# Attention steps of a macaron block: both first groups of probability transposes behind the first scores

### What does this kernel compute?

```
q  = rmsnorm(x @ Wq_a) @ Wq_b        # 32 heads, 128 plain + 64 rotary features
kv = rmsnorm(x @ Wkv_a[:, :64]) @ Wkv_b
scores = q . k * scale, causal mask
probs  = softmax(scores)
out    = (probs @ v) @ Wo
```

### What does the change do?

On TensorE a step had the order scores 0, turn 0, scores 1, turn 1, scores 2, output product, turn 2. It now has scores 0, turn 0, turn 1, scores 1, scores 2, output product, turn 2. On ScalarE the exponentials of the third score group now stand ahead of the copy of the third turn.

```diff
                 for u in STEPS:
-                    for n in range(3):
-                        if u < UNITS:
-                            scores(u, n)
-                        if n == 2 and out_of(u) is not None:
-                            out_product(out_of(u))
-                        turn_probs(u - 2, n)
+                    if u < UNITS:
+                        scores(u, 0)
+                    turn_probs(u - 2, 0)
+                    turn_probs(u - 2, 1)
+                    if u < UNITS:
+                        scores(u, 1)
+                        scores(u, 2)
+                    if out_of(u) is not None:
+                        out_product(out_of(u))
+                    turn_probs(u - 2, 2)
                     for work, i in fills(u):
                         if work in work_of:
                             work_of[work](i)
...
                     probs_turned(u - 2, 1)
                     if u < UNITS:
                         exponentials(u, 1)
+                        exponentials(u, 2)
                     probs_turned(u - 2, 2)
-                    if u < UNITS:
-                        exponentials(u, 2)
```

### What did one profiled run look like?

How to read it: one execution, slowest core, us unless ns; L and a number is a source line. 1 busy time by engine, 2 the same in 40 slices (tenths; PEclk the granted TensorE clock), 3 DMA queues, 4 the chain that set the end, 5 groups by cost and what they waited for, 6 DMA issues and landing times.

```text
span 880.5 us, 13287 instructions
## 1 busy us (share of the span) xinstructions
PE 867.1 (98%) x4731; PEld 698.3 (79%) x4731; DVE 547.5 (62%) x1469; ACT 474.5 (54%) x1196; POOL 238.8 (27%) x286
## 2 busy tenths in 40 slices
PE   8999999999999999999999999999999999999998
PEld 7788888888876878787777778787877788888886
DVE  7877563444788777777777777777776821232222
ACT  4333222345689887878788878887876201010010
POOL 3002132140325443544344434534340130000000
PEclk9999999999999999999999999999999999999999
DMA  9984411100201011101110111010016910000001
GB/s 318 353 352 188 170 31 51 57 1 0 75 8 58 33 50 48 49 1 50 49 48 1 48 49 48 18 33 28 28 65 257 420 48 0 1 35 15 1 0 48
DMA packets 17938, 69.00 MB, mean 78 GB/s; under 512 B 2128, under 2 KB 4336, under 8 KB 15056
## 3 DMA queue, kind: packets, MB, share of 16 engines
q1 hardware_dynamic: 17360, 67.08, 20.6%
q10 hardware_dynamic: 512, 1.07, 0.4%
HBM read 48.74 MB, written 19.40 MB: 77 GB/s over the span
## 4 chain that ended last, share of the span: by engine, by line
PE 91%; DVE 5%; ACT 1%; issue 1%; DMA 1%; POOL 0%; SPq 0%; ACTq 0%; POOLq 0%
PE bank L683 26%; PE bank L696 13%; PE bank L916 13%; PE bank L988 9%; PE bank L961 8%; PE bank L940 7%; PE bank L851 2%; PE bank L871 2%; PE bank L873 2%; PE bank L872 2%; PE bank L875 2%; PE bank L874 2%; PE bank L750 1%; PE bank L840 1%; DVE PR L1733 1%; DVE stat L1475 1%
## 5 line engine op out<-in xcount | busy, mean ns | idle before, releaser
L683 PE MATMUL bank<-XT,W 128*128 128x512 f32 x1040 | 247.4, 391 | 1.1 <-ACT XT L1137 0.8
L683 PEld LDWEIGHTS bank<-XT,W 128*128 128x128 f32 x1040 | 193.6, 188 | 41.8 <-issue 1.0
L1302 ACT ACTIVATE PR<-PR,low 128x512 f32<-128x512 f32 (+3 forms) x256 | 143.2, 561 | 52.7 <-DVE low L1733 51.9
L562 POOL TENSOR_TENSOR QF<-QF,SB 64x512 f32<-64x512 f32 x64 | 82.2, 1284 | 222.5 <-DVE SB L1717 220.0
L1733 DVE CUSTOM_DVE_ANT_0 PR<-bank,mask 128x512 f32<-128x512 f32 (+3 forms) x256 | 114.8, 484 | 17.1 <-PE bank L916 16.5
L1172 ACT ACTIVATE S<-bank 128x512 f32<-128x512 f32 x40 | 23.9, 598 | 168.1 <-PE bank L683 168.1
L696 PE MATMUL bank<-W,HH 128*128 128x512 f32 x352 | 109.6, 392 | 1.4 <-issue 1.4
L1558 DVE TENSOR_TENSOR H<-bank,S 128x512 f32<-128x512 f32 x40 | 27.6, 689 | 131.9 <-PE bank L683 131.7
L1313 ACT COPY PT<-bank 128x512 f32<-128x512 f32 (+1 forms) x192 | 96.5, 506 | 23.5 <-PE bank L940 22.7
L940 PE MATMUL bank<-ident,PR 128*128 128x128 f32 x640 | 102.0, 275 | 1.3 <-DVE PR L1744 1.3
L988 PE MATMUL bank<-WVO,OT 128*128 128x512 f32 x384 | 98.6, 394 | 0.0
(11 more groups left out here) (153 smaller groups left out, 1242.7 us busy)
## 6 DMA issues: line engine op xcount, KB each, us to landing
w_scratch<-W SPq DMA_DIRECT2D x11, 1536.0 KB, 7.2
W<-w_scratch SPq DMA_DIRECT2D x11, 1536.0 KB, 10.2
PV<-in_pair_v SPq DMA_DIRECT2D x16, 576.0 KB, 3.8
WF<-in_ffn_w SPq DMA_DIRECT2D x10, 768.0 KB, 13.8
PQ<-in_pair_q SPq DMA_DIRECT2D x16, 448.0 KB, 4.5
WF<-in_lora_j SPq DMA_DIRECT2D x10, 144.0 KB, 12.5
xres<-in_x SPq DMA_DIRECT2D x4, 256.0 KB, 5.4
xres<-in_x SPq DMA_DIRECT2D x1, 1024.0 KB, 15.4
```

Source lines behind the costliest of these rows:

```text
L562: nc.gpsimd.tensor_tensor(QF[r, h, :], QF[r, h, :], SB2[r, :], ALU.add).then_inc(s_qadd, 1)
L683: mm = pe.matmul(b[:], W[slot(j, n)][:, 2 * i + w, k * P:(k + 1) * P], XT[:, x, k, :], start=((k, w, x) == order[0]), stop=((k, w, x) == o ...
L1302: nc.scalar.activation(PR[u % 4][:, i:i + N], PR[u % 4][:, i:i + N], ACT.Exp, bias=low[:, u % 4, q:q + 1], scale=-1.0, accum_out=sums[:, u ...
```

### How long did it take before?

| | before |
|---|---|
| time, median of 3 runs | 882.72 us |
| profiled execution: its own time | 882.26 us |
| profiled execution: span | 880.5 us |
| TensorE busy (PE) | 867.1 us, 98% |
| VectorE busy (DVE) | 547.5 us, 62% |
| ScalarE busy (ACT) | 474.5 us, 54% |
| GpSimd busy (POOL) | 238.8 us, 27% |
| granted TensorE clock | 1.00 throughout |

### Did it help?

Run time stayed within half a per cent, up by 0.38%.

The changed kernel took 886.0 us (median of 6 runs, 885.86 to 886.18) against 882.79 us before (882.49 to 882.90) in the same session: a ratio of 1.0038, 95% interval 1.0027 to 1.0049. It is slower by 3.2 us.

A forecast was written before the change was run, and what follows sets the result against it. TensorE was taken to bound the attention steps. Of 2.8 to 4.4 us from one fee less in 55 steps, about half, 2 us, was taken, against 0.3 us allowed for the last steps: 881.0 us, range 878.6 to 883.2.

The forecast's parts named there:

- TensorE sets the pace: Attention steps: TensorE busy all 100.00 us between 500 and 600 us, so the change pays only if matmuls follow more closely.
- a fee of 0.05 to 0.08 us for the way back from transposes to scores: First score matmuls behind transposes: one fee less in each of 55 steps gives 2.8 to 4.4 us; about half taken.
- a weight load or a transpose recorded late: Score matmuls behind transposes: the fee may be only this; merged groups of eight pay it again and nothing is gained.
- spare time of VectorE takes up the shifted scores: Second and third score groups: VectorE gets input about 0.4 us later or earlier, which its free time absorbs.
- The tight last steps: Last steps without queries: third turn's copy behind an exponential waiting for VectorE, next second turn sooner; 0.3 us allowed.
- The strongest way to slower: Most steps: second turn waits for the last third turn's copy, 0.05 us each, 2.8 us, 885.5 us; any slower result 0.09.

### Why was the prediction wrong?

The prediction was 881.0 us with 878.6 to 883.2; the kernel took 886.0 us.

**The main cause.** The loss has two parts of about 1.6 us each. First, TensorE's new order takes about 0.03 us more in every step, 1.64 us from step 10 to 61, though TensorE waits for no other engine longer than before there: with TensorE's order changed alone the kernel took 884.8 us against 882.6. What each step lost is a cheap boundary, from 128-wide score matmuls to transposes, where two weight loads take 196 ns and not the 222 of the new order. Second, ScalarE's new order puts the copy of the third turn behind an exponential, and in the last steps the second turn waits for it: step 62 lost 0.61 us and step 64 lost 1.02 us.

**That TensorE sets the pace, and only the closeness of its matmuls counts: right.** It was busy for all of 100.00 us between 500 and 600 us before and after.

**The step that failed: a fee of 0.05 to 0.08 us for the way back from transposes to scores, of which half, 2 us, was taken as the gain.** It was read from the first score matmuls after a turn, which look slow. Averaged over the starts of 47 steps, the first 384-wide one takes 259 ns to the next start against 174 for the second. But the last transpose in front of it takes only 28 ns to the start of the score matmul, where each transpose before it takes 109. Together 28 + 259 = 287 ns; a transpose and a score matmul at their normal distances take 109 + 174 = 283. For the 256-wide ones it is 28 + 201 = 229 against 109 + 118 = 227. The fee is 2 to 4 ns, not 50 to 80; the start is only recorded early. Removing one such way back per step saved next to nothing. The prediction itself named a weight load or a transpose recorded late as ways in which nothing would be gained, and that was nearer; taking half of the fee all the same put a gain where there was a loss.

**What was overlooked: the other side of the turn.** In runs of narrow matmuls, starts and weight loads go at one pace: 109 ns from one transpose to the next, 110 to 112 between 128-wide score matmuls behind their first. The Trainium skill, "TensorE: Matmul & The Clock Gate", section "LDWEIGHTS (loading the stationary operand)", puts a load of P columns at about P / 1.2 ns, an estimate of 107 ns for 128. The distance of 109 ns between the starts of two loads agrees; the recorded length of one load, 140 ns for a transpose and 186 to 192 for a score matmul, does not. In the kernel before, the second turn followed 128-wide score matmuls. There the loads start 135 and then 60 ns apart, 196 for two, where after the change, with another score matmul in that place, two take 111 + 112, 222 unrounded. The old order saved this 27 ns in every step, of the 30 ns by which the stretch from the first transpose to the output product grew. Taking the same boundary away in the kernel before, by putting the three 128-wide matmuls of one score group ahead of its three 384-wide ones and merging nothing, made this stretch 26 ns longer and the kernel 884.5 us against 882.6. The same edit in the changed kernel, where no transposes stand behind the group, made the stretch 12 ns shorter and the kernel 885.0 us against 886.0. So the loss is tied to the boundary into the transposes, and not to the run of eight transposes or to the order of widths. Why that boundary is cheap was not tested; the two recorded lengths of a load point to the kind of load, but that is only argued.

**That spare time of VectorE takes up the shifted scores: right mid-loop, wrong at step 64.** From step 12 to 61 TensorE has no wait over 0.03 us; in step 11 the first turn waits 0.14 us for the normalization, against 0.20 before. In step 64 the normalization ends later, and the first turn waits 0.26 us for it with TensorE's order changed alone; that step lost 0.2 us there.

**The tight last steps: right in mechanism, sized wrong.** The prediction named the copy of the third turn behind an exponential that waits for VectorE, with the next second turn coming sooner, and allowed 0.3 us. It measured 1.63 us, together with the 0.2 us of the normalization. In steps 61 and 63 VectorE normalizes, for 1.3 us, ahead of the third row maximum, and no queries follow that would lengthen the step on TensorE. So the exponential comes late, and at step 61 the copy came 1.47 us behind its transposes instead of 0.41. With ScalarE's order changed alone only step 64 lost, 0.61 us, since at step 62 the old place of the second turn is late enough: the two parts of the change cost more together there than apart.

**The strongest way to slower, this wait in most steps at 0.05 us, giving 885.5 us:** the time was near, the way was not. The wait for the copy comes in two steps only, where it costs about 0.6 and 0.8 us, and the steady loss is no wait at all. That the forecast of this way to slower lay close to the result was luck.

**What is not of the change, and what stays open:** at the first output product the profiled execution of the changed kernel was 0.37 us behind, and those of the four experiments 0.08 to 0.52 us. These offsets tell nothing of the orders compared here: the changed kernel's 0.38 us and the largest one's 0.49 us were there already at 30 us, in code that all the kernels share. Open are why the boundary into the transposes is cheap, and the effects of the order of widths on matmuls that it does not touch: 8 to 9 ns less in the output product, and 29 ns more in the queries, the latter only where the two turns stand apart.

### What carries over to other kernels?

In a stream without idle time, judge an order by the sum from one group's start to the next over both of its boundaries; one slow-looking first matmul may only repay that it was recorded as starting early. When matmuls are narrow enough to be paced by weight loads, ask at every boundary which load follows which, because the order alone can change the distance of two loads, here from 196 to 222 ns, once for each step. And when a consumer's order moves a copy behind work that waits for a third engine, look at the steps of the loop that are special at its end, not only at the typical one.

### What did the runs show of the hardware?

- fp32 transposes of 128x128 follow each other at 109 ns and 128-wide fp32r matmuls, behind the first of their group, at 110 to 112 ns, at the full clock (granted 1.00), in all six kernels; 512-wide fp32r ones at 224 to 237. The Trainium skill, "TensorE: Matmul & The Clock Gate", section "Back-to-back issue gap", gives about 81 ns for a sustained stream at N = 128 and 131 ns at N = 512; the measured distances here are larger, and they decide.
- The first wide score matmul behind a run of transposes is recorded as starting 28 ns after the last of them, and the next start then follows over 80 ns later than usual (259 ns against 174 for the 384-wide ones, 201 against 118 for the 256-wide ones).
- From the load of the last 128-wide fp32r score matmul to the second load of the fp32 transposes behind it there are 196 ns; where loads of 256-wide fp32r matmuls follow instead, there are 222.
- The same nine score matmuls behind the same eight transposes took 1307 ns with the 384-wide ones first and 1295 with the 128-wide ones first.
